# Row chunks in TensorE's column halves, layer 0's mean row summed on GpSimd, and the last tiles of layer 1 by head halves

## The chip, the cores and the metric

The kernel runs on 8 cores of one Trainium2 chip. Each core gets all the inputs, with its own 512 of the 4096 nodes rolled to the front, and computes the output rows of these nodes; the cores exchange nothing. The time is device microseconds of the slowest core in one launch. Engines are named TensorE (PE in the rows, PEld for its weight loads), VectorE (DVE), ScalarE (ACT), GpSimd (POOL) and SyncE (SP), the last of which issues nearly all transfers.

## What is computed

Two graph layers with a layer norm in front of each and a residual around each. Cut to what matters:

```python
# x: 4096 x 64, adj: 4096 x 4096 int32
h = relu(layernorm(x))
# layer 0: one head
Wh = h @ W                                   # 64 -> 64
e = leaky_relu((Wh @ a_src)[:, None] + (Wh @ a_dst)[None, :], 0.2)
att = softmax(where(adj > 0, e, -9e15), axis=1)
x = x + elu(att @ Wh)
h = relu(layernorm(x))
# layer 1: 8 heads of 64, edge classes kidx = clip(adj, 0, 7), valid = adj >= 0
Q, K, V = h @ Qw + Qb, h @ Kw + Kb, h @ Vw + Vb
e = S1[i, kidx] + S2[j, kidx]                # scores of Q and K with a[kidx]
e = where(valid, leaky_relu(e, 0.2), 0.0)
attn = softmax(e, axis=1)                    # over j, per head
x = x + concat_heads(attn @ V) @ Pw + Pb
```

A row of layer 0 with no edge at all has equal weights over all nodes, so the kernel also needs the mean row of Wh over the 4096 nodes (`whmean`).

## The kernel before

**Layout.** The nodes j that are summed over lie on the 128 partitions, in 32 tiles (NT). A tile of probabilities `T` holds, for the 128 nodes of one tile, the unnormalized weights for all rows i of a chunk along the free axis, in fp32.

**Layer 0** computes h of all 4096 rows on every core, in four passes (NP, index p) of 1024 rows. In each pass VectorE makes 32 tiles `T0` of 128 x 1024 (L869, a ring of 8 slots), and TensorE takes them in pairs, 16 steps (index jq): `values` multiplies by the rows of Wh (L1317), `weights` sums the probabilities (L1327), both into PSUM, in chunks of 512 columns. adj comes as 64 units `raw` of 1 MB on SyncE's queue into 7 slots; ScalarE's `cast` (L381) turns each into bf16 `pos`, and in pass 0 VectorE also packs the edge classes (L284). A slot is filled again when both are done. At the end of a pass ScalarE copies its sums from PSUM to `A0s` (`sums_out`, L512), TensorE turns them so that rows lie on partitions (`sums_T`, L1374 and L1375), VectorE normalizes (`finish_step`) and makes the ELU and the layer norm in numbered steps that stand between the tiles of the next pass at places given by the tables FINISH_AT, ELU_AT and LN_AT.

**Startup.** VectorE centres x in two halves (L776), TensorE transposes it (`h_transposed`), multiplies by W0 with the score vectors appended (`w_h`), VectorE makes the inverse deviations `rr`, ScalarE and VectorE the first factors, and the first tile can be made. W0 and a0 are loaded on ScalarE's queue.

**The mean row.** ScalarE rectifies the 4096 rows into `h0`; `h_sums` (L1348) adds them with weights `rr` in 16 matmuls in pass 0; `wh_mean` multiplies by W0.

**Between the layers.** Scores of layer 1 are made in eight chunks as soon as their rows are done (`t_scores` on TensorE, `t_out` on ScalarE, L537). The first four chunks (EARLY) get their own maximum: `bmp` (VectorE, L952, behind tile 18 of the last pass), a transpose (L1468), `bm8E` (L956), `bmrepE` (L959), a matmul (L1471) and the end of it, `bmnE` (L967). ScalarE's row factors R of layer 1 (L608) wait for `bmnE`. A flag that is worked out in pass 2 from the edge classes (flagsq, flagcol, flagi) chooses between two programs; the one that runs here has two classes and so twice 32 tiles, in three segments.

**Layer 1** has 8 heads in two halves Q of four. For each tile VectorE makes eight T of 128 x 512 (L1000, in one of three slots: T0s, T1, T2), ScalarE stages the weighted rows Ws (`stage`, L632) and TensorE does, for both halves, `values` (L1512) and `weights` (L1519); even tiles begin with values, odd ones with weights. Accumulators are PSUM banks 0, 1, 2 for half 0 and 3, 4, 5 for half 1. Each segment's sums are evacuated by ScalarE (`evacuate`, L644), projected (`projected`, L1557) or transposed, and merged with those before by VectorE.

**The end.** In the last tile the weights stand first, both halves are evacuated and transposed in the middle of the values (L1548), and VectorE works out from these sums the factors `fab` of the old and the new accumulator (L1149 to L1168, with one exp on ScalarE, `factors`, L683). GpSimd scales the old accumulator O of heads 0 to 4 (L361), ScalarE that of heads 5 to 7 (L752), TensorE adds up the heads (`total`, L1591), VectorE scales the projected new ones (L1172), adds them (L1177 to L1180) and adds the total (L1182).

## Time and profile before

| | |
|---|---|
| time, median of 3 runs | 621.65 us (621.37 to 622.82) |
| the profiled execution: its time | 622.15 us |
| its span, core 7, the slowest | 620.3 us |
| spans of the other cores | 615.0 to 619.0 us |
| TensorE busy | 587.4 us, 95% |
| VectorE busy | 566.9 us, 91% |
| ScalarE busy | 437.7 us, 71% |
| GpSimd busy | 3.0 us |
| moved by DMA | 77.84 MB |

A busy share is an average over stages with different limits: an engine that is busy 95% of the span need not set the time in each of them. The trace of core 7 is the one that is read; others are named where they are used. A matmul in fp32 is two instructions of TensorE in the trace, so a run of "x8" there is four matmuls of the code.

### The profile page before, as it was taken

What the parts mean: (1) busy time and instruction counts of PE and PEld (TensorE: products, weight loads), DVE (VectorE), ACT (ScalarE), POOL (GpSimd) and SP (SyncE); (2) the same over time, 40 slices, a digit from 0 to 9 for tenths busy, and PEclk for the clock granted to TensorE, in tenths of its full rate; (3) what the DMA queues carried; (4) which work ended last, traced back from release to release, by engine and by line L of the source; (5) the groups of instructions that cost most, each with busy time, mean ns of one, the idle gap of its engine ahead of it and who ended that gap; (6) DMA issues with size and microseconds to landing.
All of it is one profiled execution on the core that took longest, in us unless ns stands there. A gap on an engine that the chain in (4) does not pass through costs nothing.

```text
span 620.3 us, 9631 instructions; the slowest of 8 cores (615.0 to 620.3 us)
## 1 busy us (share of the span) xinstructions
PE 587.4 (95%) x3558; PEld 199.9 (32%) x3558; DVE 566.9 (91%) x867; ACT 437.7 (71%) x949; POOL 3.0 (0%) x7
## 2 busy tenths in 40 slices
...
DMA packets 11765, 77.84 MB, mean 125 GB/s; under 512 B 2137, under 2 KB 2169, under 8 KB 3138
## 3 DMA queue, kind: packets, MB, share of 16 engines
...
## 4 chain that ended last, share of the span: by engine, by line
PE 60%; DMA 24%; DVE 8%; ACT 5%; issue 3%; SPq 0%; ACTq 0%; DVEq 0%
PE ps L1512 34%; DMA raw<-in_adj 22%; PE ps L1519 17%; PE ps L1317 3%; ACT pos L381 3%; DVE T L1000 2%; PE ps L1557 2%; DMA a0s<-in_a 2%; DVE T L869 2%; PE ps L1327 1%; ACT bt L478 1%; DVE stat L784 1%; DVE T0s L1000 0%; ACT wh L428 0%; PE ps L1570 0%
## 5 line engine op out<-in xcount | busy, mean ns | idle before, releaser
L1000 DVE SCALAR_TENSOR_TENSOR T<-R,th,M 128x512 f32<-128x512 f32 x336 | 227.0, 745 | 0.3 <-ACT M L622 0.3
L869 DVE SCALAR_TENSOR_TENSOR T<-r,th,pos 128x1024 f32<-128x1024 f32 x128 | 158.0, 1278 | 12.2 <-PE ps L1327 5.8
L632 ACT ACTIVATE Ws<-h,bt 128x64 f32<-128x64 f32 x512 | 131.7, 337 | 52.1 <-PE ps L1519 28.8
L1512 PE MATMUL ps<-T,Ws 128*64 128x512 f32 x672 | 151.3, 596 | 0.1
L381 ACT ACTIVATE pos<-raw 128x2048 bf16<-128x2048 int32 x64 | 121.0, 1908 | 29.4 <-DMA raw<-in_adj 29.2
L1317 PE MATMUL ps<-T,wh 128*64 128x512 f32 x512 | 121.6, 608 | 5.7 <-DVE T L869 5.7
L1000 DVE SCALAR_TENSOR_TENSOR T0s<-R,th,M 128x512 f32<-128x512 f32 x176 | 120.2, 745 | 3.3 <-PE ps L1519 3.3
L1519 PE MATMUL ps<-T,bt 128*32 128x512 f32 x672 | 80.0, 596 | 2.2 <-DVE T L1000 2.2
L1512 PE MATMUL ps<-T0s,Ws 128*64 128x512 f32 x352 | 80.3, 597 | 0.0
L1512 PEld LDWEIGHTS ps<-T,Ws 128*64 128x64 f32 x672 | 46.0, 137 | 100.5 <-issue 93.8
L622 ACT ACTIVATE M<-Mt,onesF 128x512 bf16<-128x512 bf16 x64 | 46.3, 724 | 34.4 <-DVE T L1000 21.4
L1327 PE MATMUL ps<-T,d0e 128*32 128x512 f32 x512 | 64.9, 604 | 2.3 <-DVE T L869 2.3
L1317 PEld LDWEIGHTS ps<-T,wh 128*64 128x64 f32 x512 | 33.4, 137 | 77.4 <-issue 68.6
L617 ACT ACTIVATE Mt<-code,classneg 128x512 bf16<-128x512 int8 x64 | 45.3, 708 | 0.2 <-issue 0.2
L1519 PE MATMUL ps<-T0s,bt 128*32 128x512 f32 x352 | 42.4, 596 | 0.0
L1512 PEld LDWEIGHTS ps<-T0s,Ws 128*64 128x64 f32 x352 | 23.8, 136 | 50.5 <-issue 47.5
L1519 PEld LDWEIGHTS ps<-T,bt 128*32 128x32 f32 x672 | 18.7, 109 | 53.7 <-issue 52.3
L644 ACT ACTIVATE accS<-ps 128x512 f32<-128x512 f32 x18 | 9.6, 598 | 21.8 <-PE ps L1519 11.1
L1327 PEld LDWEIGHTS ps<-T,d0e 128*32 128x32 f32 x512 | 12.0, 108 | 38.5 <-issue 29.6
L1519 PEld LDWEIGHTS ps<-T0s,bt 128*32 128x32 f32 x352 | 9.8, 109 | 25.4 <-issue 24.0
L478 ACT ACTIVATE bt<-code,halfneg 128x4096 bf16<-128x4096 int8 x4 | 14.8, 3696 | 0.0
L1557 PEld LDWEIGHTS ps<-Wb,accS 128*128 128x128 f32 x96 | 11.4, 191 | 7.5 <-issue 6.7
...
## 6 DMA issues: line engine op xcount, KB each, us to landing
raw<-in_adj SPq DMA_DIRECT2D x64, 1024.0 KB, 19.1
...
```

The lines of the kernel that those rows point to most:

```text
L381: nc.scalar.activation(pos[:, u // 2 % PN, :, u % 2 * CH:(u % 2 + 1) * CH], raw[:, u % RS, :, :], ACT.Relu)\
L478: nc.scalar.activation(junk.bitcast(bf16)[:, 0:G8 * CH], code[:, g * G8:(g + 1) * G8, :].rearrange("p t i -> p (t i)"), ACT.Square, bias=h ...
L617: nc.scalar.activation(Mt[:, u, :], code[:, jt, :], ACT.Abs, bias=classneg[:, S:S + 1])\
L622: nc.scalar.activation(M[:, m, :], Mt[:, u, :], ACT.Relu, bias=onesF[:, 0:1], scale=-1.0)\
L632: w = nc.scalar.activation(Ws[:, u, h, :], h0[:, jt, :], ACT.Copy, scale=dd[:, jt, S * H + h:S * H + h + 1])
L869: nc.vector.scalar_tensor_tensor(out=T0[:, num % TS, :], in0=r0[:, p % 2, :], scalar=th0[:, jt:jt + 1], in1=pos[:, (p * NG1 + jt // UJ) % ...
L1000: p = nc.vector.scalar_tensor_tensor(out=T[u][:, h, :], in0=R[g % 2][:, h, :], scalar=th[:, jt, S * H + h:S * H + h + 1], in1=M[:, u, :], ...
L1317: last = nc.tensor.matmul(ps[F * e:F * e + F, bank + half, :], W0e[:, jq * TG + e, :], moving(e, half), start=first, stop=last_jq)
L1327: last = nc.tensor.matmul(ps[r:r + 32, 2, :], d0e[:, jt:jt + 1].to_broadcast([P, 32]), moving(e, half), start=first, stop=last_jq, tile_po ...
L1512: last = nc.tensor.matmul(ps[p0:p0 + F, 3 * Q + hh // 2, :], Ws[:, u, h, :], T[u][:, h, :], start=(jt == j0), stop=(jt == j1 - 1))
L1519: last = nc.tensor.matmul(ps[32 * hh:32 * hh + 32, 3 * Q + 2, :], dd[:, jt, S * H + h:S * H + h + 1].to_broadcast([P, 32]), T[u][:, h, :], ...
L1557: last = nc.tensor.matmul(ps[:, bank, i * P:(i + 1) * P], accS[:, b, i * P:(i + 1) * P], Wb[:, 2 * (b // 3) + b % 3, :], start=True, stop= ...
```

## The change

1. **Startup.** W0 and a0 go to SyncE's queue, behind x and ahead of adj. VectorE zeroes only the two blocks of `w0b` that are not loaded. TensorE and ScalarE transpose the first two groups of h ahead of W0's transpose, and ScalarE's first squares stand earlier.
2. **Layer 0's sums.** The two row chunks of 512 go to the two column halves of the array (partitions 0 to 63 and 64 to 127 of one PSUM bank), the two tiles of a pair are added in place. A pass so has one bank of values and one of weights, each alternating between two places, where it had two of values and one fixed bank of weights; ScalarE evacuates two, and TensorE no longer waits at a pass's start for the weights' bank. `sums_T` is four transposes and four small matmuls, where it was eight with `pairI` and four small ones.
3. **The mean row.** GpSimd scales `h0` by `rr`, adds up the 32 tiles in five folds to `hs`, and TensorE adds the partitions with one matmul.
4. **Moved steps.** The flag's operations, the score chunk 3, the matmuls behind `bmp`, `bm8E`, `bmrepE` and `bmnE`, and the layer norm's steps 2 to 5.
5. **The end.** The last three tiles go by halves: all of half 0, then all of half 1. Sums and projections of half 0 stand between the products of half 1. VectorE's chain of small operations is made once per half, with 16 columns. GpSimd scales heads 0 to 3 and then 4 and 5, ScalarE 6 and 7.

```diff
-    OLD_P = 5
+    OLD_P = (4, 6)
...
+        def turn(n, num, Q):
+
+            first = n * NT - US
+            return num * NQ + Q + 1 if num < first else first * NQ + Q * US + num - first + 1
...
+            for t in range(2):
+                sp.dma_start(w0b[t * F:(t + 1) * F, t, 0:F], W0).then_inc(ld_w0, 16)
+            sp.dma_start(a0s[:, :], a0).then_inc(ld_w0, 16)
...
+            pool.wait_ge(rr_made, 1)
+            pool.wait_ge(ln_sq, 2)
+            pool.wait_ge(hT_ps, LN0)
+            pool.wait_ge(h_relu, 1)
+            pool.wait_ge(t0_made, 10)
+            nc.gpsimd.tensor_tensor(h0[:, :, :], h0[:, :, :], stat[:, 2, :].unsqueeze(2).to_broadcast([P, NT, F]), ALU.mult)\
+                .then_inc(h_scaled, 1)
+            pool.wait_ge(h_scaled, 1)
+            for m in range(5):
+                n = NT >> m + 1
+                pool.wait_ge(h_added, m)
+                nc.gpsimd.tensor_tensor(h0[:, 0:n, :] if n > 1 else hs[:, :].unsqueeze(1), h0[:, 0:n, :], h0[:, n:2 * n, :],
+                                        ALU.add).then_inc(h_added, 1)
...
+                for Q, (h0, h1) in enumerate(((0, OLD_P[0]), OLD_P)):
+                    pool.wait_ge(fab_made, Q + 1)
+                    nc.gpsimd.tensor_tensor(
...
-            act.wait_ge(zeroed, 1)
-            for t in range(2):
-                act.dma_start(w0b[t * F:(t + 1) * F, t, 0:F], W0).then_inc(ld_w0, 16)
-            act.dma_start(a0s[:, :], a0).then_inc(ld_w0, 16)
+            h0_transposed(0)
+            h0_transposed(1)
             act.wait_ge(w0T_ps, 1)
             nc.scalar.activation(w0T[:, :], ps[0:F, 4, 0:F], ACT.Copy).then_inc(w0T_sb, 1)
-            h0_transposed(0)
+            ln_square(0, 0, NT // 2)
             act.wait_ge(wa_ps, 1)
...
-            h0_transposed(1)
-            ln_square(0, 0, NT // 2)
...
-                for m, bank in ((2, 2), (0, 3 * (q % 2)), (1, 3 * (q % 2) + 1)):
+                for m, bank in ((1, 3 * (q % 2) + 1), (0, 3 * (q % 2))):
...
-                        act.wait_ge(den_done, 1)
+                        act.wait_ge(den_done, b // 3 + 1)
+                    elif g == last_seg:
+                        act.wait_ge(pe_quad, (n * NT - US) * NQ + b // 3 + 1)
...
-                for b in (2, 5):
-                    evacuate(last_seg, b)
...
-                factors(last_seg)
...
+                for Q in range(NQ):
+                    for jt in range(NT - US, NT):
+                        if Q > 0 or jt > NT - US:
+                            stage(n - 1, jt, range(4 * Q, 4 * Q + 4))
+                for Q in range(NQ):
+                    for b in (2, 0, 1):
+                        evacuate(last_seg, 3 * Q + b)
+                    factors(last_seg + Q, Q)
+
+                act.wait_ge(fab_made, 2)
...
-            LN_AT = {24: (0,), 25: (1,), 27: (2,), 28: (3, 4, 5), 29: (6, 7, 8), 30: (9, 10, 11, 12, 13, 14), 31: (15,)}
+            LN_AT = {24: (0,), 25: (1,), 28: (2,), 29: (3, 4, 5, 6, 7, 8), 30: (9, 10, 11, 12, 13, 14), 31: (15,)}
...
-                    if p == NP - 1 and jt == 22:
+                    if p == NP - 1 and jt == 23:
...
-                    if p == NP - 1 and jt == 28:
+                    if p == NP - 1 and jt == 29:
...
-                    if p == 2 and jt == 12:
+                    if p == 2 and jt == 22:
...
-                    for jt in range(j0, j1):
+                    for jt in range(j0, j1 if g < last_seg else j1 - US):
...
+                for Q in range(NQ):
+                    for jt in range(NT - US, NT):
+                        probs(last_seg, jt, range(4 * Q, 4 * Q + 4))
...
+                for Q in range(NQ):
...
+                    dve.wait_ge(den_tr, Q + 1)
+                    link(nc.vector.tensor_copy(denTQ, ps[:, (6, 1)[Q], :].rearrange("p (b h r) -> p b h r", b=IB, r=32)[:, :, :, 0]))
+                    dve.sem_inc(den_got, 1)
...
+                    nc.vector.tensor_tensor(fab0, ab0, rdenQ, ALU.mult).then_inc(fab_made, 1)
...
+                    for m in (2 * Q, 2 * Q + 1):
+                        h = 2 * m
+                        dve.wait_ge(proj_ps, m + 1)
+                        link.mark(nc.vector.tensor_tensor(
+                            accT[:, :, h:h + 2, :],
+                            ps[:, (2, 7, 5, 6)[m], :].rearrange("p (b h f) -> p b h f", b=IB, f=F),
+                            wide(fab[:, 1, :])[:, :, h:h + 2, :], ALU.mult))
+                    link.after_all()
+                    link(nc.vector.tensor_tensor(accT[:, :, 4 * Q:4 * Q + 2, :], accT[:, :, 4 * Q:4 * Q + 2, :],
+                                                 accT[:, :, 4 * Q + 2:4 * Q + 4, :], ALU.add))
+                    link(nc.vector.tensor_tensor(accT[:, :, 4 * Q, :], accT[:, :, 4 * Q, :], accT[:, :, 4 * Q + 1, :], ALU.add))
+                    link(nc.vector.tensor_tensor(res[:, :, :], accT[:, :, 4 * Q, :], (x1, res)[Q][:, :, :], ALU.add))
...
+            h_transposed(0)
+            h_transposed(1)
...
-                    for half in range(2):
-                        for e in range(TG):
-                            last = nc.tensor.matmul(ps[F * e:F * e + F, bank + half, :], W0e[:, jq * TG + e, :], moving(e, half),
-                                                    start=first, stop=last_jq)
+                    for e in range(TG):
+                        for half in range(2):
+                            last = nc.tensor.matmul(ps[F * half:F * half + F, bank, :], W0e[:, jq * TG + e, :],
...
-                            last = nc.tensor.matmul(ps[r:r + 32, 2, :], d0e[:, jt:jt + 1].to_broadcast([P, 32]),
+                            last = nc.tensor.matmul(ps[r:r + 32, bank + 1, :], d0e[:, jt:jt + 1].to_broadcast([P, 32]),
...
-            def h_sums(q0, q1):
...
-                for q in range(q0, q1):
-                    last = nc.tensor.matmul(ps[:, 4, 0:2], h0[:, 2 * q:2 * q + 2, :].rearrange("p t f -> p (t f)"),
-                                            stat[:, 2, 2 * q:2 * q + 2], start=(q == 0), stop=(q == NT // 2 - 1))
...
+                nc.tensor.matmul(ps[0:F, 4, 0:P], hs[:, :], onesP[:, :], start=True, stop=True).then_inc(hsum_ps, 1)
...
-                for b in (2 * part, 2 * part + 1):
-                    blk = slice(b % IB * P, (b % IB + 1) * P)
-                    nc.tensor.matmul(ps[:, 6, b * F:(b + 1) * F], A0s[:, b // IB, blk], pairI[:, :], start=True, stop=True)
...
+                for b in range(IB):
+                    blk = slice(b * P, (b + 1) * P)
+                    if part == 0:
+                        nc.tensor.transpose(ps[:, 6, blk], A0s[:, 0, blk], identF[:, :])
+                    else:
+                        last = nc.tensor.matmul(ps[:, 5 if q < NP - 1 else 7, b:IB2:IB], A0s[:, 1, blk], sel[:, :],
+                                                start=True, stop=True)
...
-                    if p == 2 and jq == 5 or p == 3 and jq == 4:
+                    if p > 1 and jq == 5:
...
-                    if p == NP - 1 and jq == 6:
+                    if p == NP - 1 and jq == 7:
...
-                    if p == NP - 1 and jq == 8:
+                    if p == NP - 1 and jq == 10:
...
-                    if g < last_seg or jt < NT - 1:
-                        first, second = (values, weights) if jt % 2 == 0 else (weights, values)
-                        for Q in range(NQ):
-                            ready(Q)
-                            first(Q)
...
-                    else:
-
-                        ready(0)
-                        weights(0)
-                        ready(1)
-                        weights(1).then_inc(den_done, 1)
...
+                    if half is not None:
+                        ready(half)
+                        if jt == NT - 1:
+                            weights(half).then_inc(den_done, 1)
+                            values(half).then_inc(pe_quad, 1)
+                        else:
+                            first, second = (values, weights) if jt % 2 == 0 else (weights, values)
+                            first(half)
+                            second(half)
+                        return
...
-                    for jt in range(j0, j1):
+                    for jt in range(j0, j1 if g < last_seg else j1 - US):
...
+                def last_dens(Q):
+
+                    pe.wait_ge(accT_done, last_seg * 6)
+                    pe.wait_ge(acc_ev, last_seg * 6 + 3 * Q + 1)
+                    for i in range(IB):
+                        last = nc.tensor.transpose(ps[:, (6, 1)[Q], i * P:(i + 1) * P],
+                                                   accS[:, 3 * Q + 2, i * P:(i + 1) * P], identF[:, :])
+                    last.then_inc(den_tr, 1)
...
+                for jt in range(NT - US, NT):
+                    products(last_seg, jt, 0)
+                products(last_seg, NT - US, 1)
+                last_dens(0)
+                products(last_seg, NT - US + 1, 1)
+                last_values(0)
+                last_values(1)
+                products(last_seg, NT - US + 2, 1)
+                last_dens(1)
...
-                for h in range(OLD_P):
+                for h in range(OLD_P[0]):
                     total(h)
...
+                last_values(2)
+                last_values(3)
+                pe.wait_ge(old_p, 2)
+                for h in range(*OLD_P):
+                    total(h)
+                for h in range(OLD_P[1], H):
+                    pe.wait_ge(old_s, (h - OLD_P[1] + 1) * IB)
                     last = total(h)
                 last.then_inc(total_ps, 1)
```

`link` in it is a helper that makes VectorE wait for its own operation before. What the change moves shows best in the order of the instructions, of which three places follow; a row is the line, the operation, output and inputs, and shape (partitions x elements of the moving operand; x8 is eight matmuls here, not eight instructions of the trace).

The end of TensorE's program, from the last run of weights on. Before, all eight heads of the last two tiles go together, then the transposes of the sums (L1548) within the values:

```order
L1519 MATMUL ps<-T,bt 32x512 x16
L1512 MATMUL ps<-T,Ws 64x512 x2
L1548 MATMUL ps<-identF,accS 128x128 x8
L1512 MATMUL ps<-T,Ws 64x512 x6
L1557 MATMUL ps<-Wb,accS 128x128 x16
L1591 MATMUL ps<-O,identF 128x256 x8
```

Now the runs are of four, L1545 being values, L1552 weights, L1613 the transposed sums of one half, L1582 the projections and L1626 the totals:

```order
L1552 MATMUL ps<-T,bt 32x512 x4
L1545 MATMUL ps<-T,Ws 64x512 x4
L1613 MATMUL ps<-identF,accS 128x128 x4
L1545 MATMUL ps<-T,Ws 64x512 x4
L1552 MATMUL ps<-T,bt 32x512 x4
L1582 MATMUL ps<-Wb,accS 128x128 x8
L1552 MATMUL ps<-T0s,bt 32x512 x4
L1545 MATMUL ps<-T0s,Ws 64x512 x4
L1613 MATMUL ps<-identF,accS 128x128 x4
L1626 MATMUL ps<-O,identF 128x256 x4
L1582 MATMUL ps<-Wb,accS 128x128 x8
L1626 MATMUL ps<-O,identF 128x256 x4
```

These twelve rows are all of half 1, from tile 29's weights on: half 0's transposes and projections have moved between its products, and half 1's transposes stand behind the last of them.

VectorE in the last pass of layer 0, from behind tile 17 on. Before, with L895 and L897 the normalizing, L952 the maximum `bmp` and L956 and L959 what follows from it:

```order
L895 TENSOR_TENSOR h<-ps,den 128x512
L952 TENSOR_REDUCE bmp<-bt 128x8
L869 SCALAR_TENSOR_TENSOR T<-r,th,pos 128x1024
L897 TENSOR_TENSOR h<-h,fin 128x512
L906 SCALAR_TENSOR_TENSOR xs<-h,xs 128x512
L869 SCALAR_TENSOR_TENSOR T<-r,th,pos 128x1024 x3
L956 TENSOR_REDUCE bm8E<-ps 8x1
```

Now, with L920 and L924, L976 and L980 in their places and L894 the tile:

```order
L920 TENSOR_TENSOR h<-ps,den 128x512
L976 TENSOR_REDUCE bmp<-bt 128x8
L894 SCALAR_TENSOR_TENSOR T<-r,th,pos 128x1024
L924 TENSOR_TENSOR h<-h,fin 128x512
L933 SCALAR_TENSOR_TENSOR xs<-h,xs 128x512
L894 SCALAR_TENSOR_TENSOR T<-r,th,pos 128x1024 x4
L980 TENSOR_REDUCE bm8E<-ps 8x1
```

The maximum stands where it stood, behind tile 18; the operation that waits for its transpose stands one tile later.

GpSimd, which before had nothing between its constants and the end, now has these (L371 scales, L377 folds):

```order
L371 TENSOR_TENSOR h<-h,stat 128x2048
L377 TENSOR_TENSOR h<-h 128x1024
L377 TENSOR_TENSOR h<-h 128x512
L377 TENSOR_TENSOR h<-h 128x256
L377 TENSOR_TENSOR h<-h 128x128
L377 TENSOR_TENSOR hs<-h 128x64
```

They come behind ScalarE's rectified rows and ahead of TensorE's one matmul for them, which stands in step 9 of pass 0.

## Rows read from the trace of the kernel before

**Rows 1.** The page: its span, and the loads of adj (KB each, us from issue to landing).

```profile
span 620.3 us, 9631 instructions; the slowest of 8 cores (615.0 to 620.3 us)
...
raw<-in_adj SPq DMA_DIRECT2D x64, 1024.0 KB, 19.1
```

**Rows 2.** Stretches of core 7: busy us of each engine, TensorE's clock, DMA share, GB/s.

```profile
217.15:290.75 73.60, 69.19 (x416) 22.00 (x417) 72.97 (x132) 48.38 (x118) 0.00 (x0) 1.00 0.19 73
0.00:61.83 61.83, 41.53 (x283) 21.58 (x285) 47.91 (x79) 42.02 (x66) 0.70 (x6) 0.94 0.94 287
61.83:214.61 152.78, 148.85 (x887) 49.99 (x883) 132.72 (x156) 121.15 (x91) 0.00 (x0) 1.00 1.00 336
```

**Rows 3.** Timeline of core 7 near 215 us: start, us, work [idle before, releaser].

```profile
214.61 1.91 ACT L381 ACTIVATE pos<-raw 128x2048 bf16<-128x2048 int32 x1 [1.86 <-DMA raw<-in_adj]
...
216.43 0.40 ACT L537 ACTIVATE bt<-ps 128x288 f32<-128x288 f32 x1
216.86 0.38 DVE L952 TENSOR_REDUCE bmp<-bt 128x8 f32<-128x128 f32 x1 [1.11 <-ACT bt L537]
```

**Rows 4.** Timeline of core 6, VectorE, the same place.

```profile
211.35 0.39 DVE L952 TENSOR_REDUCE bmp<-bt 128x8 f32<-128x128 f32 x1 [0.37 <-ACT bt L537]
```

**Rows 5.** Spans and mean granted clock of the cores.

```profile
core 6: 615.0 us, clock 0.994
```

**Rows 6.** Timeline of core 7, TensorE, layer 1's first segment.

```profile
290.75 1.06 PE L1519 MATMUL ps<-T,bt 128*32 128x512 f32 x8 [1.64 <-DVE T L1000]
```

**Rows 7.** The chain of waits at the end of the run: start, us, what.

```profile
590.62 3.57 PE ps L1519 x32
594.19 7.02 PE ps L1512 x32
...
609.54 3.78 PE ps L1557 x32
...
616.97 0.42 DVE res L1182
```

**Rows 8.** Timeline of core 7, the startup.

```profile
7.37 1.23 DVE L776 SCALAR_TENSOR_TENSOR h<-stat,xs 128x1024 f32<-128x1024 f32 x1
...
13.18 0.28 PE L1218 MATMUL ps<-identF,w0b 64*64 64x64 f32 x1 [13.18 <-DMA a0s<-in_a]
...
29.69 1.28 DVE L869 SCALAR_TENSOR_TENSOR T<-r,th,pos 128x1024 f32<-128x1024 f32 x1 [0.69 <-ACT d0e L434]
...
32.42 3.68 PE L1317 MATMUL ps<-T,wh 128*64 128x512 f32 x8 [5.47 <-DVE T L869]
```

**Rows 9.** The chain of waits: short runs standing alone (start, us, what).

```profile
225.38 0.99 PE ps L1327 x8
...
242.69 1.87 PE ps L1317 x8
...
357.11 0.59 PE ps L1570 x4
```

**Rows 10.** Timeline of core 7, the start of layer 1.

```profile
235.12 2.55 ACT L608 ACTIVATE R<-R,bmnE 128x512 f32<-128x512 f32 x4
...
240.33 5.38 DVE L1000 SCALAR_TENSOR_TENSOR T0s<-R,th,M 128x512 f32<-128x512 f32 x8
```

**Rows 11.** Timeline of core 7, the finish: VectorE and GpSimd.

```profile
606.92 0.19 DVE L1149 COPY denT<-ps 128x32 f32<-128x32 f32 x1 [9.13 <-PE ps L1548]
...
610.18 0.18 DVE L1168 TENSOR_TENSOR fab<-ab,rden 128x32 f32<-128x32 f32 x1
610.42 2.34 POOL L361 TENSOR_TENSOR O<-O,fab 128x1280 f32<-128x1280 f32 x1 [608.96 <-DVE fab L1167]
...
610.73 1.52 DVE L1172 TENSOR_TENSOR accT<-ps,fab 128x512 f32<-128x512 f32 x2 [0.37 <-PE ps L1557]
```

**Rows 12.** Timeline of core 7, pass 0: the rectified rows and `h_sums`.

```profile
49.56 1.90 ACT L484 ACTIVATE h<-h 128x2048 f32<-128x2048 f32 x1
...
67.45 0.72 PE L1348 MATMUL ps<-stat,h 128*128 128x2 f32 x5
```

215 lines of the change are left out of this document (93 added, 122 removed).

## The prediction, on record before the run

> **What bounds the kernel now.** I read the page first, then the spans of the cores, then, from the end backwards, the chain of waits, and the timelines at the places where its colour changes. The profiled execution is core 7's, 620.3 us of span [rows 1]; the run took 622.15 us, so 1.85 us lie around the span, and this run is 0.50 us above the median of 621.65. I make the sum on 622.15 and then take the 0.50 off.
>
> The kernel has three stretches with three limits.
>
> Up to about 217 us the transfers of adj set the time. From 61.83 to 214.61 us the DMA engines are busy for a share of 1.00 at 336 GB/s [rows 2]; a unit of 1024 KB so takes 3.1 us. The last link is this: ScalarE's cast of unit 60 waits 1.86 us for its transfer and starts at 214.61; `t_out` of score chunk 3 stands right behind it and runs at 216.43; VectorE's maximum `bmp`, behind tile 18 of the last pass, waits 1.11 us for that and starts at 216.86 [rows 3]. That this pins the kernel is seen by comparing cores: on core 6 the same instruction starts at 211.35 [rows 4], and its span is 615.0 [rows 5] where core 7 has 620.3. From there to the end it is 403.65 us on core 6 and 403.44 on core 7: what differs between cores differs before the pin, and everything behind it takes the same time.
>
> From 217 to 291 us VectorE sets the pace: it is busy 72.97 of 73.60 us [rows 2]. TensorE waits for its tiles a last time at 290.75, for 1.64 us [rows 6].
>
> From then on TensorE sets the time without a gap: the chain at the end is products, projections and then VectorE's finish [rows 7].
>
> **The change, part by part.**
>
> *Startup.* W0 and a0 came on ScalarE's queue behind units of adj, and TensorE's first instruction waited for them until 13.18 us, although VectorE's first centred half of x was ready at 7.37 + 1.23 = 8.60 [rows 8]. Now both come ahead of adj, and TensorE transposes first. Everything from there to the first tile of probabilities (29.69 us) hangs on this step, so I expect that tile 13.18 - 8.60 = 4.6 us earlier at most, say 4.3, at 25.4. What it is worth: the tile at 25.4 frees slots for adj sooner, but the transfers are already the limit. In the first 61.83 us they are busy for a share of 0.94 [rows 2], the first moments included, in which nothing has been issued. What can be won back is the time in which the queue ran thin, at most 0.06 x 61.83 = 3.7 us; less some 2 of that beginning it is about 1.5. I take 0.5 (bounds 0 and 1.5), since a unit lands 19.1 us after its issue in the median [rows 1]: mostly the queue is full. If the queue were no cover, the whole 4.3 would count (first rival).
>
> *Row chunks in the column halves, two banks for three, transposes for pair sums, one matmul for the 16 of `h_sums`.* All this takes work from TensorE in layer 0, and none of it lies on the path: TensorE comes to the place of `bmp` earlier and waits there for the same 216.86. I estimate that it then stands idle for about 10 us, since the products ahead of that place need tiles up to 15 of the pass, and unit 60 belongs to tiles 24 to 27, five units of 3.1 us later than tile 15's last. The trace has one comparable wait: after 5.47 us of idleness the first eight products of values took 3.68 us [rows 8] and not 1.87 [rows 9], 1.8 more. Even so TensorE should end layer 0 no later than before, because the two matmuls behind `bmp` stand one and two steps later and its stalls at them go. Price 0, covered by VectorE, which has no wait from 217 to 291; beyond the 1.64 us that TensorE has in hand there, each us would count.
>
> *VectorE's moved operations.* The maximum `bmp` keeps its place behind tile 18; what follows it (`bm8E`, `bmrepE`, the subtraction of the maximum, the steps of the layer norm) changes places by one tile, and the number of operations from 217 us to the first tile of layer 1 is the same. `bmnE` comes behind one more tile and three small operations, 1.28 + 3 x 0.2 = 1.9 us later; ScalarE's first row factors, which wait for it, go from 235.12 to about 237, 0.7 us each, and VectorE's first use is at 240.33 [rows 10]. The three flag operations go to places before the pin. Price 0, and 1 to 1 beyond some 2.5 us of lateness.
>
> *GpSimd's sum.* It multiplies 2048 elements per partition and folds 1024 + 512 + 256 + 128 + 64 = 1984. The trace has one instruction of that kind: 1280 elements in 2.34 us [rows 11], 1.83 ns each. So 4032 x 1.83 = 7.4 us, beginning behind ScalarE's rectified rows (49.56 + 1.90 - 4.3 = 47.2). Its first consumer stands where the third run of `h_sums` stood, 67.45 [rows 12], less 4.3 and less two runs of 1.05: about 61. So 14 us for 7.4: price 0, covered by some six steps of products.
>
> Whether VectorE runs beside it at full speed the trace does not show: the one GpSimd instruction runs beside multiplications that take an operand from PSUM. The bounds are no loss, and a VectorE that stands still for all of it, 7.4 us. Even this is covered as long as adj's queue stays filled: 19.1 us in the median [rows 1], less in the first 60 us; I estimate the thinnest place at 10 us. So 0 on both bounds, and 1 to 1 above 10 us.
>
> The Trainium skill, SBUF — State Buffer, "Who interferes with whom", says that a VectorE instruction with two SBUF inputs (layer 0's tile is one) and a GpSimd instruction that reads SBUF exclude each other for the whole of an instruction. No row here shows it. By this rule VectorE would lose the 7.4 us and the sum would be unchanged; it becomes the second rival only if the blocked time doubles.
>
> *The tail.* This is the part on the path. Before, TensorE ends tile 28's sums of weights halfway through the run that starts at 590.62 (32 instructions, 3.57 us), at 592.40; the last product ends at 609.54, and VectorE's last operation at 616.97 + 0.42 = 617.39 [rows 7]. After, the last three tiles go by head halves. I put the new order together from rows. Alone, 8 weight instructions take 0.99 us, 8 value instructions 1.87, four transposes 0.59 [rows 9]; joined runs are shares of the long ones: 8 weights 3.57/4 = 0.89, 16 weights 1.79, 16 values 7.02/2 = 3.51, two projected banks 3.78/2 = 1.89 [rows 7].
> First half: 0.89 + 3.51 + 1.79 + 1.87 = 8.06, to 600.46.
> Second half, with the first one's transposes and projections between: 0.99 + 1.87 + 0.59 + 1.87 + 0.99 + 1.89 + 0.99 + 1.87 = 11.06, to 611.52.
> So the last product ends 1.98 us later than before. The transposes of the second half's sums come behind it: 0.59, to 612.11. Then VectorE's chain from the copy to the two factors, which took from 606.92 to 610.18 + 0.18 = 3.44 us [rows 11], and with 16 columns for 32 perhaps 0.28 less: 3.16, plus 0.1 to begin with, to 615.4. Then two multiplications (1.52 [rows 11]), an addition of the size of one of them (0.7), three of the size of the last operation (3 x 0.42 [rows 7]) and 0.2 of gaps: 3.7, to about 619.1. Against 617.39 that is **+1.7**; with the changes between short runs a little dearer I take **+1.8**. The finish after the last product is a little shorter (7.85 before, 7.6 after), but the broken-up products and the projections among them cost more. The lower bound has no price on a short run (0.89, 1.755 and 0.51 throughout: last product at 610.7), +0.8; the upper has VectorE's chain at its old length and 0.1 more of runs, +2.2. GpSimd's two heads (512 x 1.83 = 0.9 us), ScalarE's eight scalings where there were twelve and TensorE's totals end before VectorE needs them, by about 0.8 us.
>
> **Sum:** 622.15 + 1.8 - 0.5 = 623.45 on the profiled run, 622.95 on the median; I say 622.95. Its own range is 621.65 + 0.8 - 1.5 = 620.95 to 622.15 + 2.2 = 624.35.
>
> **Rivals.**
> *The early start gets through* (faster). If the freeing of slots and not the engines' rate limits the transfers, the pin moves from 216.86 by the startup's 4.3 us: 621.65 - 4.3 + 1.8 = 619.15. For it: 287 GB/s in the first 62 us against 336 later [rows 2]. Against it: a cast that still waits 1.86 us at 214 us, on a queue filled 19 us ahead.
> *GpSimd starves adj* (slower). VectorE is held for twice the 7.4 us, and the queue runs dry after 10: 14.8 - 10 = +4.8, 627.75. It decides from 10 us of VectorE's delay on. Against it: GpSimd works in six instructions, and VectorE can come in between them.
> *The tail pays itself back.* Short runs cost nothing and the halves overlap better than I add up: about 621.2. Against it: 0.99 for 0.89.
> That the tail does not do what splitting it is for, to end sooner, is the forecast itself.
>
> **How the numbers follow.** Forecast 0.72, early start 0.13, starved adj 0.08, tail paid back 0.07. The range reaches down to the first rival, 619.1, and up to the forecast's own upper end, 624.4; left out are the starved adj and some edges, under 2 in 10. A difference of 0.3%, 1.87 us, is about what a measurement of this kernel can tell from no change: 619.8 and 623.5. The forecast lies 0.55 under the upper of these, with some 0.3 of its chance above it. Slower: 0.72 x 0.31 + 0.08 = 0.30. Faster: the early start and 0.01 of the forecast, 0.14. Same: the rest, 0.56.
>
> **What would show it.** The first tile of probabilities at about 25.4 us, and `bmp` still at 216 +- 1 on core 7, waiting for ScalarE's `t_out`: then the startup was swallowed. TensorE idle for some 10 us before `bmp`'s transpose, and still waiting for VectorE near 291. GpSimd's six instructions from 47 us, 7.4 us together, with VectorE's tiles beside them at 1.28 us (no exclusion) or longer. From the end of tile 28's weights to the last product 19.1 us (17.1 before), and 7.6 from there to VectorE's end. I am wrong if `bmp` moves by more than 1.5 us, or if the last three tiles' products run at the long runs' rate.

## The result, and the profile after

The changed kernel takes 621.44 us in the median of 20 runs, the kernel before 622.85 in 20 runs beside it: ratio 0.9981, 95% interval 0.9974 to 0.9989, so 1.2 us faster (0.7 to 1.6). The forecast was 1.3 us slower on the median of 621.65 that was known then.

The page of the profiled execution, with TensorE's two groups of layer 0 (busy us, mean ns | idle before them):

```profile
span 619.3 us, 9479 instructions; the slowest of 8 cores (616.9 to 619.3 us)
...
L1352 PE MATMUL ps<-T,wh 128*64 128x512 f32 x512 | 124.3, 618 | 9.3 <-DVE T L894 9.3
...
L1361 PE MATMUL ps<-T,d0e 128*32 128x512 f32 x512 | 65.7, 615 | 1.8 <-DVE T L894 1.6
```

The pin stands at the same place of the program, 2.7 us earlier on the slowest core, and more time passes behind it. On core 2, the slowest now (start, us, work, what was waited for):

```profile
211.94 1.91 ACT L405 ACTIVATE pos<-raw 128x2048 bf16<-128x2048 int32 x1 [1.60 <-DMA raw<-in_adj]
...
213.75 0.39 ACT L554 ACTIVATE bt<-ps 128x288 f32<-128x288 f32 x1
214.18 0.38 DVE L976 TENSOR_REDUCE bmp<-bt 128x8 f32<-128x128 f32 x1 [3.15 <-ACT bt L554]
...
214.61 0.27 PE L1501 MATMUL ps<-identF,bmp 128*8 128x128 f32 x1
```

Against [rows 3]: `bmp` still follows `t_out`, and `t_out` still follows the cast of unit 60, which waits 1.60 us for its transfer. But VectorE now waits 3.15 us there where it waited 1.11, and TensorE does *not* wait at all: it comes to `bmp`'s transpose at 214.61, busy to the last moment, where I had expected it to stand idle for some 10 us. By the prediction's own sign (`bmp` moves by more than 1.5 us) it was wrong: `bmp` came at 216.86 on core 7 before, and comes at 212.72 there now. The core with the shortest span has the same instruction at

```profile
211.59 0.38 DVE L976 TENSOR_REDUCE bmp<-bt 128x8 f32<-128x128 f32 x1 [2.79 <-ACT bt L554]
```

with spans of

```profile
core 2: 619.3 us, clock 0.983
...
core 4: 616.9 us, clock 0.989
```

So from `bmp` to the end it takes 405.12 and 405.31 us; in the mean of the eight cores 405.1, where it took 403.6 before. To VectorE's last operation alone it is 402.3 us on every core, and was 400.5 on six cores and 401.2 on two. For the slowest cores the account is then: `bmp` 2.7 us earlier, 1.8 us more from there to VectorE's last operation, 0.1 us less behind it, together the 1.0 us between the spans. Further on, on core 2, TensorE's last wait for a tile of VectorE's is at 275.88, where [rows 6] has it at 290.75:

```profile
275.88 1.07 PE L1552 MATMUL ps<-T,bt 128*32 128x512 f32 x8 [2.08 <-DVE T L1024]
```

The startup itself came out as forecast, against [rows 8]:

```profile
9.03 1.94 PE L1229 MATMUL ps<-identF,h 128*128 128x128 f32 x8 [9.03 <-DVE h L801]
...
10.90 0.31 PE L1255 MATMUL ps<-identF,w0b 64*64 64x64 f32 x1
...
25.66 1.28 DVE L894 SCALAR_TENSOR_TENSOR T<-r,th,pos 128x1024 f32<-128x1024 f32 x1 [0.29 <-ACT d0e L454]
```

TensorE begins at 9.03 where it began at 13.18, the first tile stands at 25.66 (25.4 was expected, 29.69 before). What it did to the transfers is seen in two stretches (busy us of TensorE, its weight loads, VectorE, ScalarE and GpSimd, then TensorE's clock, DMA share, GB/s), here on core 0, which has the largest difference. Before:

```profile
30.00:45.00 15.00, 13.27 (x72) 3.73 (x72) 15.00 (x16) 10.19 (x13) 0.00 (x0) 0.77 0.86 270
62.00:100.00 38.00, 38.00 (x236) 14.17 (x233) 32.20 (x30) 32.23 (x27) 0.00 (x0) 1.00 0.99 344
```

and after:

```profile
30.00:45.00 15.00, 15.00 (x84) 4.10 (x80) 15.00 (x14) 10.31 (x17) 0.00 (x0) 0.88 1.01 339
62.00:100.00 38.00, 37.16 (x224) 11.36 (x220) 37.39 (x34) 32.84 (x26) 0.35 (x1) 1.00 0.97 328
```

From 30 to 45 us the queue had run thin (0.86, 270 GB/s) and no longer does (1.01, 339); the means of the eight cores are 318 and 339 GB/s. From 62 to 100 us it is the other way round: 344 before, 328 after, in the mean 341 and 333. That second row is GpSimd's doing, as experiment 3 shows; the timeline of GpSimd and VectorE on core 2:

```profile
48.46 4.58 POOL L371 TENSOR_TENSOR h<-h,stat 128x2048 f32<-128x2048 f32 x1 [46.99 <-DVE T L894]
...
50.08 4.04 DVE L894 SCALAR_TENSOR_TENSOR T<-r,th,pos 128x1024 f32<-128x1024 f32 x1 [0.52 <-ACT pos L405]
...
53.12 8.51 POOL L377 TENSOR_TENSOR h<-h 128x1024 f32<-128x1024 f32 x4
54.05 3.38 DVE L290 TENSOR_SCALAR code<-raw 128x2048 int8<-128x2048 int32 x1
...
57.35 6.62 DVE L894 SCALAR_TENSOR_TENSOR T<-r,th,pos 128x1024 f32<-128x1024 f32 x4
...
61.71 1.18 POOL L377 TENSOR_TENSOR hs<-h 128x64 f32<-128x64 f32 x1
```

VectorE's instructions beside it are stretched: one tile 4.04 us for 1.28, the packing of the classes 3.38 for 1.22, four tiles 6.62 for 4.86, together 6.7 us. GpSimd itself needs 14.4 us from 48.46 to 62.89, not 7.4. This agrees with the Trainium skill, SBUF — State Buffer, "Who interferes with whom": instructions of the two that need the same read side exclude each other for a whole instruction. The packing has a single SBUF input and is held too; the same section counts `tensor_scalar` among what can need the shared pair.

The end, the chain (start, us, what) and then the timeline:

```profile
588.17 2.71 PE ps L1552 x24
590.89 3.58 PE ps L1545 x16
594.47 1.85 PE ps L1552 x16
596.32 1.87 PE ps L1545 x8
598.19 0.99 PE ps L1552 x8
599.19 1.87 PE ps L1545 x8
601.05 0.60 PE ps L1613 x4
```

```profile
607.41 1.94 PE L1545 MATMUL ps<-T0s,Ws 128*64 128x512 f32 x8
...
609.28 0.66 PE L1613 MATMUL ps<-identF,accS 128*128 128x128 f32 x4
...
612.73 0.17 DVE L1202 TENSOR_TENSOR fab<-ab,rden 128x16 f32<-128x16 f32 x1
...
616.09 0.42 DVE L1216 TENSOR_TENSOR res<-ps,res 128x256 f32<-128x256 f32 x1 [0.23 <-PE ps L1626]
```

Against [rows 7]: tile 28's weights end at 588.17 + 1.785 = 589.96, the last product at 609.28 (19.3 us; 19.1 expected, 17.1 before), VectorE's last operation at 616.51. From tile 28's weights to that point it is 26.55 us, before it was 24.99: **+1.56**. One step of the finish came out otherwise: TensorE's totals were to be there 0.8 us before VectorE needs them, and VectorE's last operation waits 0.23 us for them.

### The profile page after: what moved, and what is told of

The parts are those of the page before. It is cut to its first block, busy times and chain, and to the rows that moved or that the text cites. A ratio compares the mean times of both kernels' runs of the same rounds, so it can differ in the third digit from the quotient of the medians.

```text
span 619.3 us, 9479 instructions; the slowest of 8 cores (616.9 to 619.3 us)
## 1 busy us (share of the span) xinstructions
PE 585.0 (94%) x3480; PEld 191.6 (31%) x3480; DVE 575.4 (93%) x883; ACT 433.5 (70%) x941; POOL 17.7 (3%) x14
## 4 chain that ended last, share of the span: by engine, by line
PE 58%; DMA 18%; DVE 13%; issue 5%; ACT 4%; POOL 0%; SPq 0%; DVEq 0%; ACTq 0%; POOLq 0%
PE ps L1545 33%; PE ps L1552 17%; DMA raw<-in_adj 15%; DVE T L894 5%; DVE T L1024 3%; PE ps L1352 3%; DMA layer_row_scores<-srow 2%; ACT pos L405 2%; PE ps L1582 1%; DVE T0s L1024 1%; PE ps L1361 1%; ACT bt L498 1%; DMA xs<-in_x 1%; PE ps L1229 1%; PE ps L1428 0%
## 5 line engine op out<-in xcount | busy, mean ns | idle before, releaser
L894 DVE SCALAR_TENSOR_TENSOR T<-r,th,pos 128x1024 f32<-128x1024 f32 x128 | 161.8, 1311 | 8.8 <-ACT pos L405 4.0
L1545 PE MATMUL ps<-T,Ws 128*64 128x512 f32 x672 | 153.4, 602 | 0.1
L1352 PE MATMUL ps<-T,wh 128*64 128x512 f32 x512 | 124.3, 618 | 9.3 <-DVE T L894 9.3
L1552 PE MATMUL ps<-T,bt 128*32 128x512 f32 x672 | 80.3, 597 | 2.1 <-DVE T L1024 2.1
L1545 PE MATMUL ps<-T0s,Ws 128*64 128x512 f32 x352 | 80.5, 597 | 0.1
L1545 PEld LDWEIGHTS ps<-T,Ws 128*64 128x64 f32 x672 | 46.1, 138 | 101.7 <-issue 95.2
L1361 PE MATMUL ps<-T,d0e 128*32 128x512 f32 x512 | 65.7, 615 | 1.8 <-DVE T L894 1.6
L1552 PE MATMUL ps<-T0s,bt 128*32 128x512 f32 x352 | 42.8, 597 | 1.0 <-DVE T0s L1024 1.0
L1545 PEld LDWEIGHTS ps<-T0s,Ws 128*64 128x64 f32 x352 | 23.7, 136 | 51.6 <-issue 48.6
L1552 PEld LDWEIGHTS ps<-T,bt 128*32 128x32 f32 x672 | 18.6, 109 | 54.6 <-issue 53.3
L385 POOL TENSOR_TENSOR O<-O,fab 128x1024 f32<-128x1024 f32 (+1 forms) x2 | 3.0, 1476 | 548.1 <-DVE fab L1201 548.1
L1552 PEld LDWEIGHTS ps<-T0s,bt 128*32 128x32 f32 x352 | 9.6, 109 | 26.4 <-issue 24.8
## 6 DMA issues: line engine op xcount, KB each, us to landing
raw<-in_adj SPq DMA_DIRECT2D x64, 1024.0 KB, 19.3
```

The lines of the kernel that those rows point to most:

```text
L894: nc.vector.scalar_tensor_tensor(out=T0[:, num % TS, :], in0=r0[:, p % 2, :], scalar=th0[:, jt:jt + 1], in1=pos[:, (p * NG1 + jt // UJ) % ...
L1352: last = nc.tensor.matmul(ps[F * half:F * half + F, bank, :], W0e[:, jq * TG + e, :], moving(e, half), start=first and e == 0, stop=last_j ...
L1361: last = nc.tensor.matmul(ps[r:r + 32, bank + 1, :], d0e[:, jt:jt + 1].to_broadcast([P, 32]), moving(e, half), start=first, stop=last_jq, ...
L1545: last = nc.tensor.matmul(ps[p0:p0 + F, 3 * Q + hh // 2, :], Ws[:, u, h, :], T[u][:, h, :], start=(jt == j0), stop=(jt == j1 - 1))
L1552: last = nc.tensor.matmul(ps[32 * hh:32 * hh + 32, 3 * Q + 2, :], dd[:, jt, S * H + h:S * H + h + 1].to_broadcast([P, 32]), T[u][:, h, :], ...
```

## The experiments

All of them were timed in rounds beside the kernel before; a difference in us is the ratio times the 622.7 to 623.3 us that it had there.

**1. The changed kernel with the old end.**

```diff
-    OLD_P = (4, 6)
+    OLD_P = 5
...
-                for jt in range(NT - US, NT):
-                    products(last_seg, jt, 0)
-                products(last_seg, NT - US, 1)
-                last_dens(0)
...
+                        values(0, 2, 4).then_inc(pe_quad, 1)
+                        values(1).then_inc(pe_quad, 1)
```

> The changed kernel with the end of the kernel before (last tiles by all eight heads, one chain of 32 columns). Theory: from `bmp` to the end the changed kernel takes 405.1 us on every core where the kernel before takes 403.5, and the 1.6 us are the new end. Then this takes 403.5 again, and its time is 1.6 us below the changed kernel's, 2.8 below the kernel before (ratio about 0.9955). Rival: the 1.6 us arise between `bmp` and the last tiles (moved steps, later matmuls behind `bmp`); then it stays at 405 and at 1.2 us below the kernel before (0.998).

Measured: 620.56 us, ratio 0.9963 (0.9949 to 0.9978), 2.3 us below the kernel before and so 1.1 below the changed kernel. In its chain:

```profile
588.36 3.57 PE ps L1528 x32
...
607.28 3.78 PE ps L1565 x32
...
614.72 0.42 DVE res L1192
```

From 588.36 + 1.785 to 615.14 it is 25.0 us again: to VectorE's last operation the end costs 1.56 us. That was the theory. The rival holds for a small part: from `bmp` to that operation this run takes 400.8 us on every core, 402.3 in the changed kernel and 400.5 on most cores before, so 0.25 us arise ahead of the last tiles; experiment 10, with the moved steps alone, has 400.8 too. The times give the end only 1.1 us. Behind VectorE's last operation, while the output is written, the changed kernel needs 2.75 us in the mean of the cores and this run 3.20, and these 0.45 us would be the difference (2.9 to 3.3 in the means of all traces with the old end, 2.7 to 2.8 in all with the new one). Why the writing is shorter with the new end is not shown.

**2. The changed kernel with the old startup.**

```diff
-            for t in range(2):
-                sp.dma_start(w0b[t * F:(t + 1) * F, t, 0:F], W0).then_inc(ld_w0, 16)
-            sp.dma_start(a0s[:, :], a0).then_inc(ld_w0, 16)
...
+            for t in range(2):
+                act.dma_start(w0b[t * F:(t + 1) * F, t, 0:F], W0).then_inc(ld_w0, 16)
+            act.dma_start(a0s[:, :], a0).then_inc(ld_w0, 16)
```

> The changed kernel with the startup of the kernel before (W0 and a0 on ScalarE's queue). Theory: the early start filled adj's queue, which in the kernel before had run thin from 30 to 45 us (DMA share 0.86 to 1.01 on the eight cores, against 0.99 to 1.01 after); without it `bmp` falls back by 2 to 3 us on the slowest core, first tile at 29.7 us, and the time is 1 to 2.5 us above the kernel before (ratio 1.002 to 1.004). Rival: TensorE's lighter layer 0 brought `bmp` forward; then the time stays 1.2 us below the kernel before (0.998).

Measured: 625.76 us, ratio 1.0049 (1.0035 to 1.0063), 3.1 us above the kernel before, 4.2 above the changed one: the theory, and somewhat more than it gave; the rival falls. Core 0:

```profile
30.00:45.00 15.00, 13.54 (x74) 3.88 (x76) 15.00 (x16) 10.16 (x13) 0.00 (x0) 0.78 0.95 291
...
62.00:100.00 38.00, 36.76 (x210) 11.93 (x212) 38.00 (x34) 29.43 (x24) 2.60 (x3) 0.96 0.98 316
```

Without the early start the queue is thin from 30 to 45 us as before, and behind GpSimd's sum it is thinner still: 316 GB/s from 62 to 100 us. Over the first 100 us the cores load 1.25 MB less than in the changed kernel, in the mean; at 336 GB/s that is 3.7 us, most of the 4.2.

**3. The changed kernel with `h_sums` on TensorE.**

```diff
-            nc.gpsimd.tensor_tensor(h0[:, :, :], h0[:, :, :], stat[:, 2, :].unsqueeze(2).to_broadcast([P, NT, F]), ALU.mult)\
...
+                for q in range(q0, q1):
+                    last = nc.tensor.matmul(ps[:, 4, 0:2], h0[:, 2 * q:2 * q + 2, :].rearrange("p t f -> p (t f)"),
```

> The changed kernel with the 16 matmuls of `h_sums` on TensorE and nothing on GpSimd in layer 0. Theory: GpSimd's sum holds VectorE up by some 6.7 us between 48 and 62 us, and this lowers the DMA share there from 0.99 to 0.94, about 0.7 us of transfers; without it `bmp` comes about 0.7 us earlier and the time is 1.9 us below the kernel before (ratio 0.997). Rival: the hold-up is covered by the queue; 1.2 us below (0.998). Second rival: the 4 us of matmuls put back on TensorE in pass 0 cost time; above 0.998.

Measured: 621.06 us, ratio 0.9966 (0.9950 to 0.9982), 2.1 below the kernel before and 0.9 below the changed one. The two intervals overlap, and the rival's 0.998 lies within this one, so the time alone does not decide. The row of core 0 from 62 to 100 us:

```profile
62.00:100.00 38.00, 38.00 (x231) 12.91 (x235) 31.59 (x29) 33.65 (x27) 0.00 (x0) 1.00 0.99 340
```

340 GB/s where the changed kernel has 328 there; over the eight cores the means are 342.5 and 333, 0.36 MB or 1.1 us of transfers. In the trace the theory holds.

**4. The changed kernel with an earlier `t_out`.**

```diff
                 if half == 0:
...
+                    if p == 3 and g == 3:
+                        t_out(3)
                 else:
...
-                    if p == 3 and g == 3:
-                        t_out(3)
```

> The changed kernel with ScalarE's `t_out` of score chunk 3 ahead of the cast of unit 60 and not behind it. In the changed kernel VectorE waits 2.8 to 4.4 us at `bmp` for that `t_out`, which stands behind a cast that waits for its transfer. Theory: the wait, not the data, is what holds the kernel at 214 us; `bmp` goes to about 211, VectorE's wait goes, and the time falls by about 3 us, to 4.2 below the kernel before (ratio 0.993). Rival: the transfers themselves hold it; VectorE waits for the next units instead, and the time stays at 0.998.

Measured: 620.13 us, ratio 0.9953 (0.9935 to 0.9970), 2.9 below the kernel before, 1.7 below the changed one. On core 1, its slowest:

```profile
211.42 0.39 ACT L554 ACTIVATE bt<-ps 128x288 f32<-128x288 f32 x1
...
211.85 0.39 DVE L976 TENSOR_REDUCE bmp<-bt 128x8 f32<-128x128 f32 x1 [1.52 <-ACT bt L554]
...
219.54 1.91 ACT L405 ACTIVATE pos<-raw 128x2048 bf16<-128x2048 int32 x1 [2.44 <-DMA raw<-in_adj]
...
222.74 0.69 DVE L937 SCALAR_TENSOR_TENSOR xs<-sq,xs 128x512 f32<-128x512 f32 x1 [1.75 <-ACT sq L537]
```

`bmp` came 2.7 us earlier in the mean of the cores (210.5 for 213.2), but 1.75 us went into a new wait: VectorE's ELU step needs ScalarE's part of it, which stood behind the next cast that waits for its transfer. From `bmp` to VectorE's last operation it so takes 404.1 us in the mean, for 402.3. Half of the theory: not the data but the order of ScalarE's queue holds VectorE, twice.

**5. The kernel before with the changed startup alone** (the lines of experiment 2, the other way round).

> The kernel before with the changed startup alone (W0 and a0 on SyncE's queue ahead of adj, transposes first). In the changed kernel the old startup costs 4.4 us. Theory: the early start and GpSimd's sum work against each other in the same 60 us; where GpSimd does not hold VectorE up, the queue of adj is thin only from 30 to 45 us, and the startup alone brings the mean of `bmp` over the cores some 1.5 us forward and narrows the spread between cores (standard deviation 1.5 to about 1.0 us): slowest core 2 to 2.8 us below the kernel before (ratio about 0.996). Rival (parts simply add up): 4.4 below (0.993). My prediction's step: 0.5 below (0.999).

Measured: 621.71 us, ratio 0.9978 (0.9968 to 0.9987): 1.4 us below (0.8 to 2.0), less than the theory's 2 to 2.8 and far less than the rival's 4.4. Over the runs the mean span of the cores fell by 1.0 us (619.3 to 618.3) and their standard deviation from 1.45 to 1.1 us; that much of the theory holds. Over all eight cores the transfers of 30 to 45 us went from 318 to 332 GB/s. But the execution in the trace took 623.11 us, and its `bmp` is no earlier than before (214.1 us in the mean, 213.6): what was won up to 62 us is lost from 100 to 190 us, 328 GB/s for 332. On core 0, its slowest, VectorE comes to `bmp` without any wait, as on three others:

```profile
216.53 0.39 DVE L952 TENSOR_REDUCE bmp<-bt 128x8 f32<-128x128 f32 x1
```

There `t_out` is ready before it: the transfers are ahead, and TensorE's and VectorE's own work is what is late. The 0.5 us of my prediction was too little, and the 4.2 us of experiment 2 are not what the startup is worth by itself.

**6. The kernel before with GpSimd's sum alone** (the lines of experiment 3, the other way round).

> The kernel before with GpSimd's sum alone (scaling and folds on GpSimd, one matmul in place of 16). Theory: without the early start the queue of adj is too thin to cover VectorE's hold-up; DMA share from 62 to 100 us falls from 0.99 to about 0.96, 341 to some 315 GB/s, `bmp` 2 to 3 us later, ratio 1.003 to 1.005. Rival (its cost is the 0.6 us that it has in the changed kernel): 1.001. My prediction's step: 1.000.

Measured: 625.58 us, ratio 1.0039 (1.0024 to 1.0055): 2.4 us slower. On core 2 VectorE's four tiles take 11.85 us for 4.9, and GpSimd's first instruction 8.06 where the changed kernel has 4.58:

```profile
51.38 8.06 POOL L364 TENSOR_TENSOR h<-h,stat 128x2048 f32<-128x2048 f32 x1 [49.92 <-DVE T L882]
...
55.88 11.85 DVE L882 SCALAR_TENSOR_TENSOR T<-r,th,pos 128x1024 f32<-128x1024 f32 x4
```

```profile
62.00:100.00 38.00, 33.93 (x190) 10.93 (x186) 37.22 (x31) 30.02 (x25) 6.99 (x5) 0.96 0.93 312
```

About the same VectorE delay, 7 us, costs 2.4 us here and 0.9 in the changed kernel, behind the early start; that the two differ is clearer in the transfers than in the times. From 62 to 100 us the means of the cores are 341 GB/s in the kernel before, 315 here and in experiment 2, and 333 in the changed kernel.

**7. The kernel before with layer 0's sums and the moved steps.**

```diff
-                            last = nc.tensor.matmul(ps[r:r + 32, 2, :], d0e[:, jt:jt + 1].to_broadcast([P, 32]),
+                            last = nc.tensor.matmul(ps[r:r + 32, bank + 1, :], d0e[:, jt:jt + 1].to_broadcast([P, 32]),
...
-                    if p == 2 and jt == 12:
+                    if p == 2 and jt == 22:
```

> The kernel before with layer 0's sums in the column halves, two banks for three, transposes for the pair sums, and the moved steps; startup, `h_sums` and the end as before. Theory: TensorE's lighter layer 0 is covered by the transfers, the moved steps cost nothing: ratio 0.999 to 1.001. Rival: TensorE was a limit too (it is busy 97% of the time from 62 to 214 us), and the lighter layer 0 brings `bmp` forward: 0.998 or less.

Measured: 621.60 us, ratio 0.9975 (0.9963 to 0.9986), 1.6 us below: the rival. VectorE's waits for `t_out` at `bmp` are 1.0 to 4.9 us on the eight cores (0.4 to 1.1 before), so that VectorE is now ahead of the transfers there.

**8. A combination:** the changed kernel with the old end, `h_sums` on TensorE, the early `t_out`, and ScalarE's ELU steps one cast earlier in the last pass.

```diff
+                    if p == 3 and g == 4:
+                        pair_elu(2)
...
-                    if p > 0 and g == 4:
+                    if p in (1, 2) and g == 4:
                         pair_elu(p - 1)
```

> The changed kernel's startup, layer 0 sums and moved steps, with the old end, `h_sums` on TensorE, `t_out` of chunk 3 ahead of the cast of unit 60 and the last pass's ELU steps of ScalarE ahead of the cast of unit 62 (in the run with the early `t_out` VectorE waited 1.75 us for these, behind a cast that waited for its transfer). Theory, by the parts measured (0.6 for `h_sums`, 1.0 for the end, 1.3 for `t_out`, up to 1.7 for the ELU): 4 to 5.7 us below the kernel before (0.991 to 0.9935). Rival (the transfers hold VectorE at the next unit): 0.995.

Measured: 618.15 us, ratio 0.9925 (0.9909 to 0.9940), 4.7 us below, within what the parts had given.

**9 and 10. The two halves of experiment 7 apart.**

> The kernel before with layer 0's sums in the column halves alone (two banks for three, transposes for the pair sums); no step moved, `h_sums`, startup and end as before. The run with sums and moved steps was 1.5 us below the kernel before, and my prediction had priced both at nothing. Theory: TensorE's work was a second limit of layer 0, close behind the transfers, and its relief (one wait of 2.4 us at each of three pass starts, shorter sums) makes the 1.5 us: ratio 0.9975 here. Rival: the moved steps made them (VectorE's wait of 4 us for the flag's squares in pass 2 goes): 1.000 here.

> The kernel before with the moved steps alone (the flag's operations, score chunk 3, the steps behind `bmp`, the layer norm's steps). Theory (TensorE's relief made the gain of sums and moves): 1.000, at most 0.5 us either way. Rival (the moved steps made it): 0.9975.

Measured: the sums alone 623.08 us, ratio 0.9993 (0.9980 to 1.0006); the moved steps alone 623.33 us, 1.0000 (0.9990 to 1.0010). Each run contradicts the reading that the other supports: together 1.6 us, apart 0.4 and nothing. With the sums alone, core 4:

```profile
216.78 0.39 DVE L953 TENSOR_REDUCE bmp<-bt 128x8 f32<-128x128 f32 x1
```

VectorE does not wait at `bmp` on six of the eight cores. With the moved steps alone, core 1:

```profile
215.54 0.39 DVE L952 TENSOR_REDUCE bmp<-bt 128x8 f32<-128x128 f32 x1 [2.69 <-ACT bt L537]
```

it waits 2.7 to 3.5 us on all cores: VectorE is early, the transfers are not, and nothing is won. The likely reason that VectorE is early is one of the moved steps, though none was run alone. Before, VectorE waits in pass 2 for the flag's squares (core 7: us in total, times, longest):

```profile
DVE flagsq L970 <- ACT bt L478: 4.0, 1, 4.0
```

This wait, 2.6 to 4.7 us, stands in the kernel before and in experiments 5 and 9, where VectorE waits at most 1.2 us at `bmp`; it is gone in 7, 10, 11 and the changed kernel, where it waits 1.0 to 4.9 us there. It may be that both halves are needed, one for TensorE and one for VectorE, before the transfers profit; but the interval of the sums alone (from 0.9980) overlaps that of both (to 0.9986), and whether there is an interaction stays open. The theory of 9 has a mistake besides: there is no wait of 2.4 us at each pass start that the sums could have taken away. TensorE's waits, some 1 us each, stand at the ends of passes, for VectorE's last tiles, before (core 7) as with the sums alone (core 4):

```profile
134.69 1.07 PE L1327 MATMUL ps<-T,d0e 128*32 128x512 f32 x8 [1.03 <-DVE T L869]
...
132.65 1.07 PE L1327 MATMUL ps<-T,d0e 128*32 128x512 f32 x8 [1.02 <-DVE T L868]
```

**11. The changed kernel without its two costly parts.**

```diff
-    OLD_P = (4, 6)
+    OLD_P = 5
...
-            nc.gpsimd.tensor_tensor(h0[:, :, :], h0[:, :, :], stat[:, 2, :].unsqueeze(2).to_broadcast([P, NT, F]), ALU.mult)\
```

> The changed kernel without its two costly parts: startup, sums and moved steps of the change, `h_sums` on TensorE and the old end. By the parts measured alone (startup 1.4, sums and moves 1.5, which relieve different limits and so add up): 2.9 us below the kernel before, ratio 0.9953; by the parts taken from the changed kernel (1.2, and 0.9 for `h_sums`, and 1.1 to 1.6 for the end) 3.2 to 3.7, 0.994 to 0.995. Rival (startup and relief buy the same thing, and the transfers are then the only limit): 1.5 to 2 below, 0.997.

Measured: 620.88 us, ratio 0.9964 (0.9950 to 0.9978), 2.2 us below. The theory's 2.9 (0.9953) and the rival's 2 (0.997) both lie within the interval, so the run does not decide whether the two gains overlap; the 3.2 to 3.7 lie at its edge and beyond. VectorE waits 2.8 to 4.4 us for `t_out` at `bmp`: there the transfers are late. The two costly parts together cost 1.1 us by this run, where 1.1 (experiment 1) and 0.9 (experiment 3) would give 2.0, and each of these figures is uncertain by about 1 us.

**12. The combination of 8 with two `t_out` one cast earlier still.**

```diff
-                    if p > 1 and g == 2:
-                        t_out(2 * (p - 2))
+                    if p == 2 and g == 2:
+                        t_out(0)
+                    if p == 3 and g == 2:
+                        t_out(3)
```

> The combination that was 4.7 us below the kernel before, with `t_out` of chunks 2 and 3 of the last pass one cast earlier still (ahead of the casts of units 58 and 59). In the combination VectorE still waited up to 1.8 us at `bmp` for `t_out`. Theory (order of ScalarE's queue still holds `bmp`): up to 1 us less, ratio 0.991. Rival (it now waits for the data of its tiles instead): 0.9925 as before.

Measured: 617.16 us, ratio 0.9900 (0.9883 to 0.9917): 6.2 us below the kernel before, 5 below the changed one. On core 7, its slowest:

```profile
203.46 1.91 ACT L383 ACTIVATE pos<-raw 128x2048 bf16<-128x2048 int32 x1 [0.60 <-DMA raw<-in_adj]
...
205.28 0.39 ACT L535 ACTIVATE bt<-ps 128x288 f32<-128x288 f32 x1
...
210.07 0.41 ACT L535 ACTIVATE bt<-ps 128x288 f32<-128x288 f32 x1 [1.78 <-PE ps L1403]
...
211.93 0.38 DVE L956 TENSOR_REDUCE bmp<-bt 128x8 f32<-128x128 f32 x1
```

`t_out` of chunk 3 now waits for TensorE's scores and no longer stands behind a waiting cast; VectorE comes to `bmp` without a wait on every core, and the rival falls.

## Why the prediction was wrong

The sum's terms, forecast and measured, in us:

| term | forecast | measured |
|---|---|---|
| startup | -0.5 (0 to -1.5) | -1.4 alone (5); -4.2 by taking it out of the changed kernel (2) |
| sums and moved steps | 0 | -1.6 together (7); -0.4 and 0 apart (9, 10) |
| GpSimd's sum | 0 | +2.4 alone (6); +0.9 by taking it out of the changed kernel (3) |
| the end | +1.8 (0.8 to 2.2) | +1.56 to VectorE's last operation; +1.1 by the times (1) |
| all | +1.3 | -1.2; the parts by the times -1.4 - 1.6 + 0.9 + 1.1 = -1.0 |

Each part is uncertain by 0.6 to 1.1 us to either side (the +0.9 is not clear of nothing), so that the sum comes close to the whole says little. The sign of the change came out wrong because two terms, the startup and TensorE's relief with the moved steps, were worth more than the end and GpSimd's sum cost.

**The end was right**, in mechanism and nearly in size: [rows 7] and [rows 9] gave each run, and the runs came out at 0.99, 1.87, 0.60. What it left out is the writing of the output behind VectorE's last operation, 0.45 us shorter with the new end.

**The startup was mis-sized.** The step that failed is "I take 0.5 (bounds 0 and 1.5), since a unit lands 19.1 us after its issue in the median [rows 1]: mostly the queue is full." The median is over the whole run; in the 15 us that counted the queue was not full on seven of eight cores. The windows of the eight cores come near the 1.4 us of experiment 5: from the kernel before to the changed one 318 to 339 GB/s from 30 to 45 us and 296 to 304 from 45 to 62, (21 x 15 + 8 x 17) / 336 = 1.3 us. The bound of 1.5 had it, the value chosen within it was argued from the wrong row. Nor is the share of busy time that the bound was built on a good measure: before, it is 0.99 in the mean both from 45 to 62 us and from 62 to 100, at 296 and 341 GB/s. Besides, the thin stretch differed from core to core (share 0.86 to 1.01), and the time is the slowest core's: with the startup alone the slowest core was 1.5 us above the mean over the runs, where it had been 2.0 (experiment 5). So of its gain some 1.0 us is in the mean of the cores and 0.5 in their spread.

**TensorE's relief and the moved steps were priced at 0, and a step behind each is wrong.** The first is "it then stands idle for about 10 us". I had counted when the data of tile 15 arrive, and not how fast TensorE takes them. By the page above its products need (124.3 + 65.7) / 128 = 1.48 us for each of layer 0's tiles, and a tile is 1.55 us of transfers; over the 32 tiles of a pass that leaves some 2 us, not 10, and its other work has to fit in as well. Before, with the longer sums (some 3.0 us of each pass, 1.6 now), it was nearly as slow as the transfers, busy 148.85 of 152.78 us in [rows 2]. A wait for the weights' bank, which the change was also to spare it, does not show in the trace of the kernel before. The second is "The three flag operations go to places before the pin. Price 0": VectorE's wait of 4 us for the flag's squares goes with them, and the price left it out (experiments 9 and 10). Together sums and moved steps were worth 1.6 us; how the gain comes about, since neither half gives it alone, stays open. Experiments 5, 7 and 11 fit two limits side by side: with the startup alone VectorE reaches `bmp` without a wait on half of the cores, with sums and moves alone the transfers are late, and with both it is the transfers.

**GpSimd's sum** held VectorE up nearly as long as its bound had it (6.7 of 7.4 us), although GpSimd took twice the time that its rate alone gave (14.4 for 7.4). The step that failed is "Even this is covered as long as adj's queue stays filled ... I estimate the thinnest place at 10 us". The place is thinner: alone, the sum took the transfers of 62 to 100 us from 341 to 315 GB/s and cost 2.4 us, and it is the early start that keeps them at 333 in the changed kernel (315 without it, experiment 2). That was the second rival's mechanism, at a smaller price and from a shorter delay than the 10 us that it named.

**The rivals.** Nearest in time was the third, the tail paying itself back (about 621.2), and that is luck: the end cost nearly what the forecast said, and other terms made up for it. The first, the early start getting through (619.15), is by its mechanism half right: the early start is worth more than the forecast gave it, but not the 4.3 us of the first tile, unless GpSimd's sum stands behind it.
